# Mamba mixer: softplus' exponential moved into the convolution stage, the order of z's silus changed, and the products with an empty or unused state left out

### What does this kernel compute?

```python
zxbcdt = einsum("bld,ed->ble", u, W_in)              # z 1024, xBC 1280, dt 16
xBC = silu(causal_conv4(xBC) + conv_b)               # x 1024, B 128, C 128
dt_s = softplus(dt + dt_bias); dA = exp(-dt_s * exp(A_log))   # 16 heads
state0 = zeros((batch, 16, 64, 128))
def step(state, inp):
    state = dA_t * state + x_t * (dt_t * B_t)
    return state, C_t . state
y = ys + x * D
yg = y * silu(z)
yn = yg * rsqrt(mean(yg * yg) + eps) * norm_w
return einsum("bld,ed->ble", yn, W_out)
```

### What was edited?

Softplus' exponential goes from the start of the z stage to behind the last input of the convolution stage, and log1p ahead of the last channel group's convolution on DVE. The last convolution's silu goes from behind z's first two silus to behind its fifth, and the decay sums come one half of a unit earlier on PE. The first tile of a sequence forms no C x S: no zeroing of S, no scaling, no product of it; x D is written straight to y, and the new state is a copy of B x xw. The last tile forms no xw, no B x xw and no new state. The semaphore counts follow; where only counts change, the diff is cut.

```diff
-CS_UNIT = 8
+CS_UNIT = (7, 1)
 # GpSimd
-                    def zero_state():
-                        after(m_S, 0, TPB)
-                        pool.tensor_tensor(S[:, 0], zero[:].broadcast_to([P, DI]), zero[:].broadcast_to([P, DI]), ALU.add)\
-                            .then_inc(m_zero, 1)
...
-                            after(m_C, n, TPB)
-                            after(m_S, n, TPB)
-                            pool.wait_ge(m_zero, i + 1)
-                            pool.tensor_tensor(S[:, (n + 1) % 2].rearrange("p (h d) -> p h d", d=HD),
-                                               S[:, n % 2].rearrange("p (h d) -> p h d", d=HD),
-                                               each(dec[:, hq], HD), ALU.mult).then_inc(m_Sd, 1)
-                            after(m_xdt, n + 1, TPB)
-                            after(m_D, n, TPB)
-                            pool.tensor_tensor(xw[:].rearrange("p (h d) -> p h d", d=HD),
...
+                            if 0 < n < TPB - 1:
+                                after(m_C, n - 1, TPB - 1)
+                                after(m_S, n, TPB - 1)
+                                pool.tensor_tensor(S[:, (n + 1) % 2].rearrange("p (h d) -> p h d", d=HD),
+                                                   S[:, n % 2].rearrange("p (h d) -> p h d", d=HD),
+                                                   each(dec[:, hq], HD), ALU.mult).then_inc(m_Sd, 1)
+                            if n < TPB - 1:
+                                after(m_xdt, n + 1, TPB)
+                                after(m_D, n, TPB - 1)
+                                pool.tensor_tensor(xw[:].rearrange("p (h d) -> p h d", d=HD),
...
-                            pool.tensor_tensor(y[:, n % 2], y[:, n % 2], xD[:], ALU.add).then_inc(m_yd, 1)
+                            if n:
+                                after(m_yc, n, TPB - 1)
+                                after(m_xD, n + 1, TPB)
+                                pool.tensor_tensor(y[:, n % 2], y[:, n % 2], xD[:], ALU.add).then_inc(m_yd, 1)
 # ScalarE
                                     conv_in(n, c)
...
+                                    if c == NCH - 1:
+                                        after(m_dx, j + 1, BPB)
+                                        act.activation(d_e[:], d_z[:], ACT.Exp).then_inc(m_de, 1)
                                     if c >= 1:
                                         conv_out(n - 1, c - 1)
...
                                 if u == 5:
-                                    after(m_dx, j + 1, BPB)
-                                    act.activation(d_e[:], d_z[:], ACT.Exp).then_inc(m_de, 1)
                                     act.wait_ge(m_wo_lo0, 2)
...
                                                    ACT.Silu).then_inc(m_z, 1)
-                                if u == 5:
-                                    conv_out(j * NCH + NCH - 1, NCH - 1)
+                                    if (u, half) == (7, 0):
+                                        conv_out(j * NCH + NCH - 1, NCH - 1)
 # VectorE
                             if c == NCH - 3:
                                 softplus()
-                        log1p()
+                            if c == NCH - 2:
+                                log1p()
                         sums_by_row()
...
-                                ins = dve.tensor_tensor(heads_of(xD[:, hs]), heads_of(bank[4 + half][:]),
+                                ins = dve.tensor_tensor(heads_of((xD if n else y[:, 0])[:, hs]), heads_of(bank[4 + half][:]),
...
-                            after(m_C, n + 1, TPB)
...
+                            if n:
+                                after(m_C, n, TPB - 1)
...
+                                    ins = dve.tensor_tensor(heads_of(y[:, n % 2, hs]), heads_of(bank[6 + half][:]),
...
+                            if n == 0:
+                                after(m_D, n + 1, TPB - 1)
+                                after(m_C, 0, TPB - 1)
+                                own.mark(dve.tensor_copy(new[:, 0:DI // 2], bank[4][:]))
+                                dve.tensor_copy(new[:, DI // 2:DI], bank[5][:]).then_inc(m_S, 1)
+                            elif n < TPB - 1:
...
 # TensorE
-                                if u == CS_UNIT:
-                                    decay_sums()
                                 for half in range(2):
                                     n = j * 8 + (u - 5) * 2 + half
+                                    if (u, half) == CS_UNIT:
+                                        decay_sums()
...
+                            if n:
+                                after(m_S, n, TPB - 1)
+                                for half in range(2):
+                                    ins = pe.matmul(bank[6 + half][:], xc[:, 1, tt], S[:, n % 2, half * 512:(half + 1) * 512],
+                                                    start=True, stop=True)
+                                ins.then_inc(m_C, 1)
...
+                            if n < TPB - 1:
+                                after(m_xw, n + 1, TPB - 1)
+                                after(m_xD, n + 1, TPB)
+                                for half in range(2):
+                                    ins = pe.matmul(bank[4 + half][:], Bt, xw[:, half * 512:(half + 1) * 512],
+                                                    start=True, stop=True)
+                                ins.then_inc(m_D, 1)
+                            if n:
+                                after(m_yc, n, TPB - 1)
```

More of the change, by code:

```diff
@@ L421, in program @@
     m_res = sem("m_res")
-    m_zero = sem("m_zero")
     H0, LO0, ST0 = 2, 2, 1
@@ L710, in turn @@
                                 rms(j * TB - 1)
-                            if u == 1 and j == 0:
-                                zero_state()
                         for q in range(TB):
@@ L725, in turn @@
-                            after(m_xdt, n + 1, TPB)
-                            after(m_D, n, TPB)
-                            pool.tensor_tensor(xw[:].rearrange("p (h d) -> p h d", d=HD),
-                                               xdt[:].rearrange("p (h d) -> p h d", d=HD),
-                                               each(wd[:, hq], HD), ALU.mult).then_inc(m_xw, 1)
+                            if 0 < n < TPB - 1:
[4 more added lines that the diff above has]
+                                                   each(dec[:, hq], HD), ALU.mult).then_inc(m_Sd, 1)
@@ L730, in turn @@
+                            if n < TPB - 1:
+                                after(m_xdt, n + 1, TPB)
+                                after(m_D, n, TPB - 1)
+                                pool.tensor_tensor(xw[:].rearrange("p (h d) -> p h d", d=HD),
+                                                   xdt[:].rearrange("p (h d) -> p h d", d=HD),
+                                                   each(wd[:, hq], HD), ALU.mult).then_inc(m_xw, 1)
                             if q >= 1:
                                 rms(n - 1)
-                            after(m_yc, n + 1, TPB)
@@ L733, in turn @@
-                            after(m_xD, n + 1, TPB)
-                            pool.tensor_tensor(y[:, n % 2], y[:, n % 2], xD[:], ALU.add).then_inc(m_yd, 1)
+                            if n:
+                                after(m_yc, n, TPB - 1)
+                                after(m_xD, n + 1, TPB)
+                                pool.tensor_tensor(y[:, n % 2], y[:, n % 2], xD[:], ALU.add).then_inc(m_yd, 1)
                             after(m_z, 8 * (j + 1), 8 * BPB)
@@ L975, in turn @@
                                     if c == 1:
-                                        after(m_D, j * TB, TPB)
+                                        after(m_C, max(j * TB - 1, 0), TPB - 1)
+                                        after(m_D, j * TB, TPB - 1)
+                                    if c == NCH - 1:
+                                        after(m_dx, j + 1, BPB)
+                                        act.activation(d_e[:], d_z[:], ACT.Exp).then_inc(m_de, 1)
                                     if c >= 1:
@@ L983, in turn @@
                                     after(m_dtT, j + 1, BPB)
-                                    after(m_yd, j * TB, TPB)
+                                    after(m_yd, max(j * TB - 1, 0), TPB - 1)
                                     act.activation(dtT, bank[3][0:HEADS, :], ACT.Copy).then_inc(m_dtc, 1)
@@ L1483, in turn @@
                                 if half == 0:
-                                    after(m_xw, n, TPB)
+                                    after(m_xw, n, TPB - 1)
                                     after(m_E, 2 * n, 2 * TPB)
@@ L1493, in turn @@
                                 y_lo(n - 1)
-                            after(m_yd, n, TPB)
+                            after(m_yd, max(n - 1, 0), TPB - 1)
+                            if n == 0:
+                                after(m_F, 2 * (n - 1), 2 * TPB)
```

(39 more changed lines are left out.)

### Where does the old version spend its time?

How to read it: one execution, slowest core, us unless ns; L and a number is a source line. 1 busy time by engine, 2 the same in 40 slices (tenths; PEclk the granted TensorE clock), 3 DMA queues, 4 the chain that set the end, 5 groups by cost and what they waited for, 6 DMA issues and landing times. The chain is left out here.

```text
span 1593.6 us, 22816 instructions
## 1 busy us (share of the span) xinstructions
PE 1508.2 (95%) x8514; PEld 1285.0 (81%) x8514; DVE 1038.5 (65%) x1744; ACT 738.4 (46%) x1271; POOL 795.4 (50%) x490
## 2 busy tenths in 40 slices
PE   6989999999999998999998999899989999999999
PEld 5867999998877786777777778778668999999877
DVE  6564566566466887686777767757574565666465
ACT  3311666666522555454355445533213666666311
POOL 2101677777355436535644643662022777776442
PEclk9999999999999999999999999999899999999999
DMA  7031687776554120021011001004223777876253
GB/s 295 27 109 63 208 282 268 269 271 230 182 170 119 40 88 6 14 71 37 1 55 65 1 29 52 19 19 178 75 62 104 266 272 254 284 270 246 71 166 126
DMA packets 70718, 213.80 MB, mean 134 GB/s; under 512 B 8080, under 2 KB 8080, under 8 KB 69712
## 3 DMA queue, kind: packets, MB, share of 16 engines
q1 hardware_dynamic: 48528, 154.66, 27.6%
q0 software_dynamic: 11360, 37.23, 8.0%
q10 hardware_dynamic: 10720, 20.45, 3.6%
HBM read 179.28 MB, written 33.03 MB: 133 GB/s over the span
## 5 line engine op out<-in xcount | busy, mean ns | idle before, releaser
L608 POOL TENSOR_TENSOR g_lo<-g_raw,g_hi 128x1408 fp32r<-128x1408 f32 x54 | 179.0, 3316 | 254.2 <-ACT g_hi L759 251.9
L608 POOL TENSOR_TENSOR u_lo<-u_raw,u_hi 128x1408 fp32r<-128x1408 f32 x54 | 174.4, 3230 | 70.2 <-ACT u_hi L759 70.2
L1699 PE MATMUL bank<-u_hi,xgT 128*128 128x352 f32 x624 | 168.5, 333 | 0.0
L1699 PE MATMUL bank<-g_hi,xgT 128*128 128x352 f32 x624 | 162.8, 323 | 0.0
L1722 PE MATMUL bank<-d_hi,hT 128*128 128x512 f32 (+1 forms) x468 | 159.7, 395 | 1.8 <-DVE hT L1065 1.8
L697 POOL TENSOR_TENSOR w_hl<-w_raw,w_hl 128x1024 fp32r<-128x1024 f32 x35 | 85.7, 2449 | 122.5 <-ACT w_hl L759 122.5
L1651 PE MATMUL bank<-xs,g_hi 128*128 128x512 f32 (+1 forms) x384 | 128.7, 418 | 9.5 <-DVE gate L1214 6.2
L1667 PE MATMUL bank<-d_hi,hT 128*128 128x512 f32 (+1 forms) x384 | 127.7, 405 | 5.6 <-DVE hT L1065 5.1
L808 ACT ACTIVATE gate<-bank 128x512 f32<-128x512 f32 (+1 forms) x48 | 28.6, 596 | 219.5 <-PE bank L1651 219.5
L1405 DVE SCALAR_TENSOR_TENSOR acc<-pre,cw,acc 128x512 f32<-128x512 f32 x120 | 125.2, 1043 | 4.3
L1065 DVE TENSOR_TENSOR hT<-bank,hT 128x384 fp32r<-128x384 f32 x78 | 43.0, 552 | 128.6 <-ACT hT L759 128.6
(11 more groups left out here) (261 smaller groups left out, 3658.0 us busy)
## 6 DMA issues: line engine op xcount, KB each, us to landing
g_raw<-in_w_gate SPq DMA_DIRECT2D x54, 704.0 KB, 5.9
u_raw<-in_w_up SPq DMA_DIRECT2D x54, 704.0 KB, 6.6
d_raw<-in_w_down SPq DMA_DIRECT2D x54, 512.0 KB, 5.0
w_raw<-in_w_in SPq DMA_DIRECT2D x36, 512.0 KB, 3.5
routed_y<-ys ACTq DMA_DIRECT2D x32, 512.0 KB, 4.6
d_raw<-in_w_down SPq DMA_DIRECT2D x54, 192.0 KB, 5.3
token_x<-xn SPq DMA_DIRECT2D x8, 1024.0 KB, 5.7
X<-in_x SPq DMA_DIRECT2D x4, 1024.0 KB, 9.9
```

Of the source, the lines that this page charges most:

```text
L608: pool.tensor_tensor(half_of(piece, 1, s), raw_at[piece][s % RING][:], half_of(piece, 0, s).bitcast(F), ALU.subtract)\
L1699: ins = pe.matmul(dst[:, 0:FE], xgT[:, n % 2, hx, kc], half_of(piece, hw, NS + j)[:, kc], start=(m == 0), stop=(m == 3 * KD - 1))
```

### How fast was the old version?

| what | value |
|---|---|
| time, median of 3 runs | 1596.79 us (1590.33 to 1598.18) |
| profiled execution: its time, its span | 1595.33 us, 1593.6 us |
| PE, DVE, ACT, POOL busy in the span | 95%, 65%, 46%, 50% |
| block from 797 to 913 us: PE, DVE, ACT, POOL busy, of 116.0 us | 108.62, 87.31, 58.51, 58.72 us |
| granted clock of TensorE, whole span | 0.981 |
| ACT table load, each | 1.28 us |
| ACT exponential of softplus (d_e), L989 | 0.26 us |
| ACT silu of the convolution (xc), L950 | 0.63 us |
| POOL scaling of the state (S <- S, dec), L722 | 1.90 us |

### What happened to the run time?

New time over old: 0.9961, so close to no change.

| what | before | after |
|---|---|---|
| time, median of 20 runs | 1596.95 us (1590.33 to 1602.41, and one run of 2493.2) | 1589.46 us (1586.26 to 1596.19) |
| ratio of after to before | | 0.9961 (95% interval 0.9949 to 0.9974) |
| span of the profiled execution | 1593.6 us | 1587.4 us |
| mixer, from its first convolution matmul to the first matmul of the layer behind it | 541.4 us | 536.0 us |
| ahead of the mixer; behind it | 535.2; 516.9 us | 540.1; 511.4 us |

The stages outside the mixer are the same program in both. Over the six profiles of this study they took 534.2 to 540.1 us ahead of the mixer and 511.4 to 516.9 us behind it, so they cannot be read to a few us from one profile each. Inside the mixer one can go stage by stage.

A forecast was written before the change was run, and what follows sets the result against it. The prediction took PE to set the mixer's pace, busy 108.6 of 116.0 us in the block shown. Its terms, 5.0 + 0.5 - 1.6 = 3.9 us off 1596.8, gave 1593 us, range 1585 to 1600.

The forecast's parts named there:

- First tile without C x S: First tile of each sequence, twice: C x S (1.94 us) and PE's 0.70 us wait go; gain 2 x 2.5 = 5.0 us.
- Last tile without B x xw: Last tile of each sequence: 1.9 us goes, DVE's reads still bind; about 0.4 us, second sequence's hidden; 0.5 us in all.
- Start of z: Start of z stage, four times: PE waits for z's second weights instead of the silu; 0.4 us lost each, 1.6 us.
- Moving log1p and the decay sums frees nothing: Start of z stage: earlier log1p and sums gain nothing, since PE never waits for them there.
- The rival: Z stage: late last convolution's silu holds z's banks, 2 to 3 us in each of four blocks; 1602 us, slower 0.06.
- most tiles of the scan run without a gap: Scan in the mixer: most tiles have no gap on PE, so PE's stretches and waits were counted; no size given.

### Why was the prediction right, and what it left out?

The prediction was a gain of 3.9 us, 1593 us, with 1585 to 1600 as its range. Measured were 6.2 us (4.2 to 8.1) and 1589.46 us. The direction and the range held; the sum was 2.3 us too small, just below the measured interval.

The main cause of the gain is the first tile of each sequence without C x S, 2.4 us each at an equal clock. With only the products with an empty or unused state and the zeroing of S left out the kernel was 7.7 us faster; with the new order of softplus and silus alone it was 4.0 us slower. No kernel left out the first tile's product by itself: its share is read from the stages of the profiles.

- **First tile without C x S, predicted 2 x 2.5 us.** Right at an equal clock. In the second sequence the scan's first block fell from 66.48 to 64.08 us, by 2.40: the 1.94 us of C x S and the 0.70 us wait for DVE's product of it went, and 0.18 us of a new gap came. In the first sequence the forecast 2.5 us did not show: the block fell by 0.84 us only (66.44 to 65.60), since TensorE ran at 1.2 GHz there after the change: B x xw took 3.36 us, where it takes 1.88 at 2.4 GHz.
- **Last tile without B x xw, predicted 0.5 us for both.** Right in kind, too small: the blocks that end with it fell by 0.56 and 0.31 us, and the forecast had given the second almost nothing, as hidden by the chain through y. The matmuls that left took 1.88 us each, but the product behind them then waited 0.94 us for DVE to read C x S out of the banks that it writes. Work taken out in front of a wait that ends at its own time is not a gain of its length.
- **Start of z, predicted 0.4 us lost in each block, where the removal of the silu's wait looks like 2.86 us gained.** Right. PE waited 3.26 us instead of 2.86. The exponential and both table loads still stand ahead of the rounding of the second z weights on ScalarE, and GpSimd's 2.4 us stand behind that. The proof is the kernel in which the weights were rounded ahead of the exponential: the wait was 1.39 us, ended by the silu, and the time fell from 1589.8 to 1578.14 us.
- **Moving log1p and the decay sums frees nothing.** Right: DVE's wait for the sums fell from 23.6 to 11.1 us, and no wait of PE ended on them in either kernel. The rival, a late last convolution that holds z's banks, did not come: its silu ran 0.62 us at 858.22, and PE went on without a gap.
- **What the sum left out: the zeroing of S.** It had no term. In the first sequence it stretched a small copy on DVE from 0.16 to 1.85 us, and through DVE's convolution, ScalarE's silu and its rounding the third weight unit came 1.66 us later; PE waited 1.28 us for that, and a slow stretch followed. Block 1's convolution took 35.27 us in both kernels with the zeroing, and 33.58 to 33.63 us in all four profiles without it, 1.65 us less: 0.3 of waits, the rest of clock. In the second sequence it cost nothing (38.35 and 38.36 us). There too the silu came 1.5 us earlier without the zeroing, but ScalarE then waited for PE's dt projection, 1.70 us where it had waited 0.19, and the rounding started at the same place, 20.8 us into the stage.
- **What the sum left out too: the granted clock.** A slow stretch costs 1.4 to 1.5 us, more than three of the z terms. Up to the mixer's last tile the kernel before has four and the one after three; the one behind the zeroing's wait is among those that went, a lucky part of the gain as far as the forecast goes. The mixer's 5.4 us are thus 4.2 us of work and waits (2.4 + 2.3 for the first tiles, 0.9 for the last, 0.3 for the zeroing's wait, less 1.7 for z) and about 1.2 us of clock. That clock part is shown for these two profiles alone: over the runs on one chip the mean granted clock was 0.979 both for the kernel before and for the change, too coarse to show one stretch.
- **A reading that did no harm: "most tiles of the scan run without a gap" on TensorE.** Over the mixer's 16 tiles PE waits 13 times for DVE's half of the transposed y (yT) in the kernel before, up to 1.0 us and 8.6 us in all. After the change it is 8.8 us, so the sum did not suffer.

The Trainium skill, in "TensorE: Matmul & The Clock Gate", section "What's actually happening", says that the array's clock has two states, 1.2 GHz by default or idle and 2.4 GHz once it is kept busy, and that the same kernel can show a different number of slow matmuls from run to run. The trace agrees on the levels (0.50 and 1.00 granted). The change's 20 runs agree on the second point: their mean granted clock lay between 0.975 and 0.985, and their times between 1586.26 and 1596.19 us. Its two profiles, though, show the slow stretches in the same three stages. Equal waits do not decide it: behind 3.26 and 3.24 us z of block 3 was slow and z of block 4 was not. With the new order alone the mixer grew by 6.1 us, of which the waits at z are 1.8; the rest comes with slow stretches, seven (one of double length) against four.

What stays open: 0.8 us between the 6.2 us measured and the mixer's 5.4. The stages outside the mixer vary by 5.5 to 5.9 us between profiles of the same code, so no profile here can assign it, and the interval holds both.

### What carries over to other kernels?

When an engine's order has A, B, C and a wait for C ends last, moving B ahead of A moves B's cost, table loads included, onto what A feeds: look for the next input of the waiting engine and compute when it comes, before counting the wait as gained. Work taken out of the bottleneck engine pays in full only up to the next wait that ends at its own time; work on an engine with time to spare is not free where it stretches another engine's instruction that the bottleneck's inputs hang on, so follow the chain from both. Read waits of 1 us and more on TensorE together with the granted clock behind them.

### What did the runs show of the hardware?

- Behind eight matmuls of 16 columns (1.06 us) and a wait of 1.28 us TensorE worked at 1.2 GHz for over 3 us, in both kernels that have this wait; behind one of 3.24 us it stayed at 2.4 GHz. With z's waits cut to 1.39 us the slow stretches left z and came back in three scans (one profile), behind the 1.36 and 0.69 us waits that had been there all along without them in the kernel before.
- A DVE copy of 128x3 values took 1.85 us beside GpSimd's zeroing and ended with it (549.61 and 549.59 us), against 0.16 us.
- DVE work with both inputs in SBUF stretched where GpSimd ran beside it. After the change one step of log1p on 128x64 values took 2.30 us, under GpSimd's low half of the weights, against 0.23 us before:

```profile
847.45 2.30 DVE L1427 SCALAR_TENSOR_TENSOR d_p<-d_p,d_z 128x64 f32<-128x64 f32 x1
```

The Trainium skill states this in "SBUF — State Buffer", section "Who interferes with whom": a DVE instruction with two SBUF inputs contends with a GpSimd instruction that reads SBUF. The trace agrees, and at this place it cost nothing: PE waited for the sums behind log1p in neither kernel.
